# Start, stage boundary and last product of a gated cross-attention and feed-forward kernel: weight product split by itself, V behind the first energies, store waits moved, last two products exchanged

## The edit

- The product Wk'Wq is scaled and split by itself, ahead of the context; the maxima of Wv and Wskip are reduced by a second `partition_all_reduce`, and their splits follow after `u_make(0, 1)` on ScalarE and after `shift(0)` on VectorE. `ps_wt[1]` and `ps_wt[2]` move to the banks `ps_s`.
- V of batch 0 (`g_or_v(0, 2)`, `g_or_v(0, 3)`) is made on TensorE after `energy(0)` and `energy(1)`; its splits are queued in steps 0 and 1.
- Batch 0's pieces of u are one step further ahead: four instead of three ahead of the loop, and steps 0 to 3 make pieces 4 to 7; step 4 makes none.
- SP no longer waits for the x1 stores at the end of the first block. In the second block SP waits for them ahead of its first load, and ScalarE ahead of its first `w_quad`.
- In the last job the products come in the order 0, 1, 2, 3, 4, 6, 5. Region (1, 0) is stored ahead of region (0, 1), which is stored in two halves of 256 KB, each after its own VectorE result.

The core of the diff (the definitions of `w_max`, `w_low`, `w_scale`, `w_high` only give names to the loops that are removed):

```diff
-            ps_wt = [ps_g[0][:, :], ps_g[1][:, :], ps_e[1][:, 0, :]]
+            ps_wt = [ps_g[0][:, :], ps_s[0][:, :], ps_s[1][:, :]]
...
-                n = g + 3
-                return divmod(n, STEPS) if 0 <= n < NG else (None, None)
+                n = g + 4 if g < STEPS // 2 else g + 3
+                return divmod(n, STEPS) if g != STEPS // 2 and n < NG else (None, None)
...
-                    for q in range(NQ):
-                        sp.wait_ge(s_x1_stored[q], 16 * B)
...
                     pool.wait_ge(s_first, 1)
+                    pool.wait_ge(s_wmax, 1)
+                    nc.gpsimd.partition_all_reduce(wmaxa[:, 0:1], wmax[:, 0:1], P, RMAX).then_inc(s_wmaxa, 1)
                     ctx_max(0)
                     pool.wait_ge(s_wmax, 3)
-                    nc.gpsimd.partition_all_reduce(wmaxa[:, :], wmax[:, :], P, RMAX).then_inc(s_wmaxa, 1)
+                    nc.gpsimd.partition_all_reduce(wmaxa[:, 1:3], wmax[:, 1:3], P, RMAX).then_inc(s_wmaxa, 1)
                     rstd_of(0)
-                    for i in range(3):
+                    for i in range(4):
                         u_low(0, i)
...
+                    act.wait_ge(s_wsc, 4)
+                    w_high(0)
+                    ctx_high(0)
...
                     u_make(0, 0)
                     u_make(0, 1)
-                    gv_high(0, 2)
-                    gv_high(0, 3)
+                    act.wait_ge(s_wsc, 8)
+                    for i in (1, 2):
+                        w_high(i)
                     u_make(0, 2)
+                    u_make(0, 3)
...
                         exp_tile(g, 1)
+                        if g < 2:
+                            gv_high(0, 2 + g)
...
+                    w_max(0)
+                    ctx_absmax(0)
+                    w_max(1)
+                    w_max(2)
+                    w_scale(slice(0, 1), 0)
+                    ctx_scale(0)
+                    dve.wait_ge(s_wsc, 4)
+                    w_low(0)
+                    stats_of(0, 0)
+                    ctx_low(0)
+                    for i in range(1, STEPS - 1):
                         stats_of(0, i)
                     gv_low(0, 0)
-                    for i in range(STEPS - 2, STEPS):
-                        stats_of(0, i)
+                    stats_of(0, STEPS - 1)
                     aggregate(0)
                     gv_low(0, 1)
+                    shift(0)
+                    w_scale(slice(1, 3), 1)
+                    dve.wait_ge(s_wsc, 8)
+                    for i in (1, 2):
+                        w_low(i)
...
                     sum_scale(0)
-                    gv_low(0, 2)
-                    gv_low(0, 3)
...
                             row_scale(g)
+                        if g < 2:
+                            gv_low(0, 2 + g)
...
-                    for k in range(4):
-                        if k < 2:
-                            pe.wait_ge(s_wtl, k + 1)
-                        else:
-                            pe.wait_ge(s_gv, k - 1)
+                    pe.wait_ge(s_wtl, 1)
+                    for k in range(2):
                         g_or_v(0, k)
-                    pe.wait_ge(s_wtl, 3)
...
                             energy(g)
+                        if g < 2:
+                            pe.wait_ge(s_wtl, 3)
+                            pe.wait_ge(s_gv, 1 + g)
+                            g_or_v(0, 2 + g)
...
+                    for q in range(NQ):
+                        sp.wait_ge(s_x1_stored[q], 16 * B)
                     load_xh(0)
...
                         store(job, AREAS[1])
-                        store(job, AREAS[2])
+                        if job + 1 < JOBS:
+                            store(job, AREAS[2])
                     store(JOBS - 1, AREAS[3])
+                    for h in range(2):
+                        sp.wait_ge(s_ev, ev_of(JOBS - 1, 5, h))
+                        cols = slice(1024 + CH * h, 1024 + CH * (h + 1))
+                        sp.dma_start(out_tiles[B - 1, 0, :, cols], xr[:, 1, 0, cols]).then_inc(s_stored[1][1], 16)
...
                     AT = {2: (0, 1), 3: (3, 2), 5: (4, 6), 6: (5,)}
+                    for q in range(NQ):
+                        act.wait_ge(s_x1_stored[q], 16 * B)
...
-                                product(B * p + b, k // 2, k % 2)
+                                product(B * p + b, order(B * p + b)[k // 2], k % 2)
```

More of the change, by code:

```diff
@@ L455, in p_high, with w_high @@
                                              scale=rinv[:, i:i + 1]).then_inc(s_pnh, 1)
-                    ctx_high(0)
-                    act.wait_ge(s_wsc, 4)
-                    for i in range(3):
+                    def w_high(i):
                         nc.scalar.activation(wt[:, i, 0, :, :].rearrange("p t c -> p (t c)"), ps_wt[i],
                                              ACT.Copy, scale=wscale[:, i:i + 1]).then_inc(s_wth, 1)
+                    act.wait_ge(s_wsc, 4)
+                    w_high(0)
+                    ctx_high(0)
                     act.wait_ge(s_gates_in, 32)
@@ L659, in ffn_scale, with w_max @@
                                                 ALU.mult, ALU.mult).then_inc(s_fsc, 1)
-                    dve.wait_ge(s_half, 1)
-                    ctx_absmax(0)
-                    for i in range(3):
+                    def w_max(i):
                         dve.wait_ge(s_wt_ps, i + 1)
@@ L666, in _, with w_low @@
                                                 apply_absolute_value=True).then_inc(s_wmax, 1)
[L667 to L670, removed]
-                        stats_of(0, i)
-                    ctx_low(0)
-                    dve.wait_ge(s_wsc, 4)
-                    for i in range(3):
+                    def w_low(i):
                         dve.wait_ge(s_wth, i + 1)
@@ L680, in _, with w_scale @@
                             op0=ALU.mult, op1=ALU.subtract).then_inc(s_wtl, 1)
-                    for i in range(2, STEPS - 2):
+                    def w_scale(cols, n):
+                        dve.wait_ge(s_wmaxa, n + 1)
+                        power_of_two(wpow[:, cols], wrec[:, cols], wscale[:, cols], wmaxa[:, cols], IN_EXP,
+                                     s_wsc, 4 * n)
+                    dve.wait_ge(s_half, 1)
+                    w_max(0)
[9 more added lines that the diff above has]
+                    for i in range(1, STEPS - 1):
                         stats_of(0, i)
                     gv_low(0, 0)
-                    for i in range(STEPS - 2, STEPS):
-                        stats_of(0, i)
+                    stats_of(0, STEPS - 1)
                     aggregate(0)
                     gv_low(0, 1)
+                    shift(0)
[3 more added lines that the diff above has]
+                        w_low(i)
                     nc.vector.tensor_scalar(c_exp[:, :], wpow[:, 0:1], 2.0 ** (-4 - U_EXP - GV_EXP - 2 * IN_EXP),
@@ L695, in _ @@
                                             ).then_inc(s_wsc, 1)
-                    shift(0)
-                    dve.wait_ge(s_wsc, 8)
+                    dve.wait_ge(s_wsc, 12)
                     dve.wait_ge(s_wtl, 3)
                     sum_scale(0)
-                    gv_low(0, 2)
-                    gv_low(0, 3)
                     for i in range(3):
@@ L939, in ev_of, with order @@
             def ev_of(job, i, h):
+                if job == JOBS - 1 and i >= 5:
+                    return EV * job + {6: 11 + h, 5: 13 + h}[i]
                 return EV * job + {1: 1 + h, 2: 3 + h, 3: 6 + 2 * h, 4: 9 + h, 5: 11 + h, 6: 13 + h}[i]
+            def order(job):
+                return (0, 1, 2, 3, 4, 6, 5) if job == JOBS - 1 else range(NP)
             def add_of(job, i, h):
@@ L1043, in _ @@
                         store(job, AREAS[1])
-                        store(job, AREAS[2])
+                        if job + 1 < JOBS:
+                            store(job, AREAS[2])
                     store(JOBS - 1, AREAS[3])
+                    for h in range(2):
+                        sp.wait_ge(s_ev, ev_of(JOBS - 1, 5, h))
+                        cols = slice(1024 + CH * h, 1024 + CH * (h + 1))
+                        sp.dma_start(out_tiles[B - 1, 0, :, cols], xr[:, 1, 0, cols]).then_inc(s_stored[1][1], 16)
                     for i in range(2):
                         for r in range(4):
-                            sp.wait_ge(s_stored[i][r], 16 * B)
+                            sp.wait_ge(s_stored[i][r], 16 * (B + (1 if (i, r) == (1, 1) else 0)))
                 @block.gpsimd
@@ L1280, in evict @@
                     def evict(job, k):
-                        i, h = divmod(k, 2)
+                        i, h = order(job)[k // 2], k % 2
                         if i == 0:
```

## What the kernel has to compute

```python
def xattn(up, down):                       # up: layernorm(x), down: ctx
    q = einsum('oc,bcn->bon', Wq, up)
    k = einsum('oc,bcm->bom', Wk, down)
    v = einsum('oc,bcm->bom', Wv, down)
    p = softmax(einsum('bcn,bcm->bnm', q, k) / sqrt(256), axis=-1)
    return einsum('oc,bcn->bon', Wskip, up) + einsum('bnm,bcm->bcn', p, v)
x1  = x + tanh(g_xattn) * xattn(layernorm(x), ctx)
out = x1 + tanh(g_ffn) * (layernorm(x1) @ W.T + bias + lora(layernorm(x1)))   # W: 2048 x 2048, 8 adapters of rank 16
```

## The kernel as it stood

| | |
|---|---|
| median of 3 runs (lowest to highest) | 2221.31 us (2219.18 to 2225.33) |
| the profiled execution's own time | 2223.93 us |
| its span, first to last instruction | 2222.1 us |
| TensorE busy | 2176.7 us, 98% of the span |
| VectorE, GpSimd, ScalarE busy | 1527.6, 971.5, 903.8 us |
| mean granted TensorE clock | 0.994 of full speed |

### Profiler output for the unedited kernel

The page is one execution under the profiler, slowest core; times in us unless marked ns, Lnnn a source line. Parts: engine busy times, 40 slices in busy tenths (PEclk is TensorE's granted clock), DMA queues, the critical chain, the costliest instruction groups (busy, mean ns, idle before and its releaser), DMA issues.

```text
span 2222.1 us, 28468 instructions
## 1 busy us (share of the span) xinstructions
PE 2176.7 (98%) x10208; PEld 1015.5 (46%) x10208; DVE 1527.6 (69%) x2701; ACT 903.8 (41%) x1589; POOL 971.5 (44%) x714
## 2 busy tenths in 40 slices
PE   5999999999999999989999999999999999999999
PEld 2444444444444444444444444444454444444444
DVE  6888888988888888876545454545575656565653
ACT  5666777677777677553111111111351111111110
POOL 1112222222211222155445354444587767777775
PEclk8999999999999999999999999999999999999999
DMA  5677777777778777847686767767748676676763
GB/s 174 154 175 177 171 185 182 179 183 177 175 177 183 180 169 178 176 146 216 187 217 176 219 170 214 184 200 199 223 150 239 168 215 176 208 192 201 198 187 98
DMA packets 624956, 409.77 MB, mean 184 GB/s; under 512 B 524848, under 2 KB 542256, under 8 KB 624688
## 3 DMA queue, kind: packets, MB, share of 16 engines
q1 hardware_dynamic: 620208, 391.18, 68.4%
q10 hardware_dynamic: 4608, 16.78, 2.8%
HBM read 181.41 MB, written 100.66 MB: 127 GB/s over the span
## 4 chain that ended last, share of the span: by engine, by line
PE 53%; DVE 1%; ACT 1%; issue 1%; DMA 0%; POOL 0%; POOLq 0%; ACTq 0%; DVEq 0%
PE ps_b L1367 5%; PE ps_b L1369 5%; PE ps_b L1368 5%; PE ps_a L1367 5%; PE ps_c L1369 5%; PE ps_c L1367 5%; PE ps_a L1369 5%; PE ps_a L1368 5%; PE ps_c L1368 5%; PE ps_d L1367 2%; PE ps_d L1369 2%; PE ps_d L1368 2%; DVE uc L1233 1%; ACT wc L1161 0%; ACT wc L1168 0%
## 5 line engine op out<-in xcount | busy, mean ns | idle before, releaser
L1096 POOL TENSOR_TENSOR xr<-xr,run 128x512 f32<-128x512 f32 x256 | 354.3, 1394 | 318.6 <-DVE run L1288 239.2
L362 POOL TENSOR_TENSOR ul<-u,uh 128x512 f16<-128x512 f32 x128 | 158.4, 1240 | 619.6 <-ACT uh L425 513.5
L1192 ACT ACTIVATE un<-u32n 128x512 f16<-128x512 f32 x192 | 115.6, 627 | 503.4 <-DVE u32n L1272 215.5
L764 PE MATMUL ps_s<-pt,vh 128*128 128x512 f16 x1024 | 304.5, 379 | 3.1 <-issue 2.3
L1277 DVE TENSOR_TENSOR un<-u32n,un 128x512 f16<-128x512 f32 x192 | 247.4, 1306 | 39.6 <-ACT un L1192 35.8
L444 ACT ACTIVATE pf<-ps_e,nbias,e_scale 128x512 f32<-128x512 f32 x256 | 198.6, 776 | 136.9 <-DVE nbias L588 136.6
L1302 DVE SCALAR_TENSOR_TENSOR xr<-ps_b,a_ffn,xr 128x512 f32<-128x512 f32 x64 | 48.0, 751 | 281.1 <-PE ps_b L1369 264.6
L605 DVE SCALAR_TENSOR_TENSOR pn<-pf,rinv,pn 128x512 f16<-128x512 f32 x256 | 180.9, 748 | 60.6 <-ACT pn L454 56.6
L454 ACT ACTIVATE pn<-pf,rinv 128x512 f16<-128x512 f32 x256 | 171.0, 715 | 111.1 <-DVE rinv L599 111.1
L1198 ACT ACTIVATE run<-ps_a,a_ffn 128x512 f32<-128x512 f32 x64 | 43.7, 687 | 422.8 <-PE ps_a L1369 414.9
L764 PE MATMUL ps_e<-gh,uh 128*128 128x512 f16 x512 | 195.5, 382 | 7.9 <-POOL ul L362 4.8
(11 more groups left out here) (169 smaller groups left out, 4109.0 us busy)
## 6 DMA issues: line engine op xcount, KB each, us to landing
xb<-in_x SPq DMA_DIRECT2D x64, 512.0 KB, 5.6
x_scratch<-xb SPq DMA_DIRECT2D x64, 512.0 KB, 4.5
u32n<-x_scratch SPq DMA_DIRECT2D x32, 1024.0 KB, 7.1
xr<-x_scratch SPq DMA_DIRECT2D x64, 512.0 KB, 6.6
acc_scratch<-xr SPq DMA_DIRECT2D x64, 512.0 KB, 6.0
xr<-acc_scratch SPq DMA_DIRECT2D x64, 512.0 KB, 6.9
out<-xr SPq DMA_DIRECT2D x64, 512.0 KB, 4.9
wscan<-in_L_ffn_W ACTq DMA_DIRECT2D x32, 512.0 KB, 4.1
```

The costliest lines, as they stand in the source:

```text
L362: nc.gpsimd.tensor_tensor(ul[:, ct, cols], u32[:, ct, :], uh[:, ct, cols], ALU.subtract).then_inc(s_ul, 1)
L764: ins = nc.tensor.matmul(dst, lhs, rhs, start=first and n == 0, stop=last and n == len(ops) - 1)
L1096: nc.gpsimd.tensor_tensor(o, o, run[:, h, :], ALU.add).then_inc(s_add, 1)
L1192: nc.scalar.activation(un[:, SLOT[i], 0, :], operand(i), ACT.Copy).then_inc(s_uhi, 1)
```

## A guess before measuring

PE was taken to bound all but the start, the block boundary and the tail. Gains of 1.2 + 4.9 + 2.0 = 8.1 us gave a median of 2213.2 us, range 2210.5 to 2218.5.

## Timing with the edit

About level: a run takes 0.21% less time than it did.

| | before | after |
|---|---|---|
| median | 2222.07 us (22 runs, 2219.18 to 2225.71) | 2217.87 us (22 runs, 2215.24 to 2223.53) |
| ratio, 95% interval | | 0.9979 [0.9973, 0.9985] |
| profiled execution, own time | 2223.93 us | 2218.36 us |
| its span | 2222.1 us | 2216.5 us |

The change gives 4.7 us by the ratio (0.0021 x 2222; interval 3.3 to 6.0), 5.6 in the two profiled executions. That lies inside the range, but under the 0.3% from which the prediction counted a gain as measurable. It forecast 8.1.

What follows compares the result with a forecast made beforehand.

Steps and rivals of the forecast that it cites:

- Start, +1.2 predicted: Start of the kernel, up to `energy(4)`: 1.2 us gained, bounds 0 and 2.2.
- the second row maximum starts at 31.2: Step 0 on VectorE: the second row maximum starts at 31.2 instead of 32.03 us, 0.8 earlier.
- `energy(4)` at 53.7: End of the start on PE: `energy(4)` starts at 53.7 us, against 54.89 in the profile before.
- VectorE's free time, 30.4 by my sum: Step 0: VectorE has finished the work queued ahead of the row maxima at 30.4 us.
- the slower rival: Start: GpSimd's exchange ahead of `rstd_of(0)` comes into the open, up to 7.85 us each; 2229 us, chance 0.05.
- 1.5 us for the same effect: First sum piece: after a 4.7 us wait PE runs at half clock for about 3 us, costing 1.5.
- Boundary, +4.9 predicted: Between the blocks: without SP's store wait, at full clock, VectorE starts 4.9 us earlier; bounds 2.15 and 5.3.
- the ScalarE wait that costs nothing: Start of block 2: ScalarE's moved store wait falls due at 956.2 us, before its first real work; no cost.
- moves as a whole: Block 2 up to the first job: the chain of VectorE, ScalarE and GpSimd shifts intact, keeping the 4.9 us.
- Tail, +2.0 predicted: End of the kernel: last store issued 1.35 us earlier and half the size; 2.0 us gained, bounds 1.3 and 2.0.
- the start gives nothing: Rival at the start: VectorE reaches the row maxima as late as before; 6.9 or 6 us gained, 2215, chance 0.13.
- the falling clock: Rival at the boundary: PE's clock falls in the gap, leaving 2.15 us there; 5.35 in all, 2216.0, chance 0.27.

Runs made afterwards that it cites:

- order_dve: Changed kernel with VectorE's `a_sum` and `wsk` of batch 0 moved to the end of step 0, three `stats_of` to the end of step 1; 2215.71 us.
- clock_start: Changed kernel with 24 idle matmuls ahead of `energy(0)` and 12 ahead of the first sum piece; 2215.90 us, ratio 0.9973.
- boundary_only: Kernel before with only the x1 store waits moved from the end of block 1 into block 2; 2217.74 us, ratio 0.9986.
- hold_x: Changed kernel with the loads of x and context of batch 1 held back until the first `rstd` is made; 2215.47 us, ratio 0.9970.
- clock_boundary: Kernel before with 16 idle matmuls behind PE's last sum piece of block 1, store wait kept; 2219.49 us, ratio 0.9989.
- probe_hold: Changed kernel with a small GpSimd operation behind the start's last partition reduction and batch 1's x and context loads held until the first `rstd`; 2214.91 us.
- boundary_tail: Changed kernel without the start's part, so only the moved store waits and the new last job; 2215.12 us, ratio 0.9972.
- start_only: Kernel before with only the start's part of the change; 2222.02 us, ratio 1.0002.

## Looking back

### Why the prediction was right and wrong, step by step

**Start, +1.2 predicted, 0 in the two traces: the wrong step.** It was the row maxima, "the second row maximum starts at 31.2", and behind it `energy(4)` at 53.7. They came at 32.53 and 54.88. VectorE's free time, 30.4 by my sum, can be put right from the rows:

- `shift` at 22.53 instead of 21.5: +1.03. This is the mechanism that I named as the slower rival, GpSimd's exchange coming into the open. I had it at 7.85 us, beside a free time of 8.9, and so hidden; it took 10.0, and 1.0 of it was open. This size is one execution's: in five other profiles with the same start and loads `shift` came at 21.78 to 22.35. What lengthens it, the loads of x and the context beside it, I did not think of. In the kernel before `rstd` began right when the variance came (22.41 and 22.32), so that trace only bounds the exchange.
- `a_sum` 1.00 instead of 0.14: +0.86, beside GpSimd's low half, in all six profiles in which it stands there.
- `wsk` 0.47 instead of 1.1: -0.63.

30.4 + 1.03 + 0.86 - 0.63 = 31.66; the first maximum starts at 31.63. So the list of operations was right and three of its sizes were not. `a_sum`, which multiplies two columns, stood until GpSimd's low half was done; `wsk` started 0.1 us behind that and ran at 0.47. In order_dve, without `a_sum` in front, the next operation with two columns, `skscale`, stood in its place: it took 0.88 us for 0.14 and ended at 29.16, with GpSimd's low half of 27.98 (29.14). The Trainium skill (SBUF — State Buffer, "SBUF: two separate sides") names VectorE's operations with two SBUF inputs, beside a GpSimd operation that reads SBUF, as those that block. The traces agree; I had weighed the rule for `wsk` alone.

I also left out that PE's longer gap ahead of `energy(0)`, 7.22 for 3.10 us, puts all of it at half clock (before, eight of its twelve matmuls). This is the second bound that held the maxima. At the first sum piece, where I counted 1.5 us for the same effect, it cost 1.3: 4.04 us from there to G (49.55 to 53.59), where the same matmuls of clock_start are done in 2.75 (49.17 to 51.92).

**Boundary, +4.9 predicted, 4.88 in VectorE's gap of that profile, 3.8 over all.** PE's start behind VectorE's work (0.48 us for 0.65), the gap (2.00 for 2.2), full clock, VectorE's first work (958.25 for 958.1) and the ScalarE wait that costs nothing stood as predicted, in this execution. Two things were off. The clock is not settled by the gap: three of nine profiles lost it, 1.3 to 1.7 us each at VectorE's first work, and the kernel before is not always as badly off as in the trace that I read (8.90, elsewhere 8.03). The Trainium skill (TensorE: Matmul & The Clock Gate, "What's actually happening") says that the monitor's window runs free of the kernel, and the nine profiles agree. I gave this the weight of a rival and not of a term, which was too little. And "moves as a whole" held only to 3.9: the normalisation at 968.87 took 3.81 us for its pair beside GpSimd's products (2.72 before, 2.71 in boundary_only, 2.37 to 4.79 over all profiles).

**Tail, +2.0 predicted, 1.84 measured.** 1.35 from the addition, the rest from the smaller store, which lands in 2.2, between my bounds of 2.0 and 2.6.

**Sum.** The forecast's 8.1 less 1.2 at the start, 1.1 at the boundary and 0.2 at the tail is 5.6, at the upper part of the measured 3.3 to 6.0. Nearest to what happened was the case "the start gives nothing", with part of the falling clock. That the median lies inside the range is owed to the range's upper end, which those two cases had set; the forecast gain of 8.1 us is missed by 3.4.

### What to carry to other kernels

A lead at a start is worth only what the next common point of the engines lets through: work out for each engine when it reaches that point, and where two arrive together, expect little from helping one. An exchange of GpSimd's work that stands hidden in a trace has only been bounded; a change that shortens its cover, or puts loads beside it, brings it out. Where PE waits some 2 us, take the clock behind the wait as a chance with a price, not as a fact read from one profile, or give PE idle matmuls.

### What the runs showed of the hardware

- **The clock behind short gaps.** At the boundary a gap of 2.00 us kept the upper level in six profiles and lost it in three. A second place behaves alike: near 1600 us PE waits for the last weights. In the changed kernel that gap of 2.07 kept the clock, in hold_x one of 2.23 lost it and cost 1.7 us. The length doesn't decide there either: clock_boundary kept the clock behind 2.23, probe_hold lost it behind 2.06. The stretches behind it, changed kernel and hold_x:

```profile
1600.00:1602.00 2.00, 1.52 (x8) 1.00 (x9) 2.00 (x4) 1.70 (x4) 1.87 (x2) 1.00 0.98 325
```

```profile
1598.00:1600.00 2.00, 1.84 (x6) 1.32 (x7) 1.61 (x3) 1.31 (x3) 2.00 (x3) 0.55 1.04 357
1600.00:1602.00 2.00, 2.00 (x7) 1.20 (x6) 0.00 (x0) 0.69 (x1) 1.05 (x1) 0.59 1.07 344
```

  A third place is the waits for the weights near 975 to 995, where all but boundary_only and order_dve lost the clock, each at least once. Added up from the granted clock from 940 us on, my estimate of what is lost runs from nothing (boundary_only, order_dve) over 1.7 us (changed kernel) and 5.1 (kernel before) to 6.8 (probe_hold). That is likely much of why single executions of one kernel differ by several us; with one profile of each it is not shown.
- **Block 1 is not a rigid full stretch.** At the start of some batches PE waits up to 1 us for the low half of the next context, as before near 400 us and boundary_tail not. The 1.1 us by which boundary_tail is ahead at GpSimd's reduction near 44 us became 2.3 by 176 and 4.2 by 930. Whether the lead made that is open: start_only has none at `energy(4)` and as short a block 1 behind it (896.3 us, boundary_tail 895.8). The same stretch, kernel before and boundary_tail:

```profile
389.00:405.00 16.00, 15.09 (x71) 6.69 (x69) 13.90 (x33) 10.21 (x18) 3.29 (x3) 1.00 0.67 181
```

```profile
389.00:405.00 16.00, 16.00 (x76) 7.23 (x75) 13.93 (x35) 11.58 (x21) 4.27 (x3) 1.00 0.79 203
```
